# A Mamba-and-experts layer: a slot of its own for each step, and a state sum by accumulating transpositions

## The diff under test

Each step of a chunk (not only PE's jobs) gets an entry in a table of its engine, counted in slots from the chunk's own start, with other entries for the first and the last two chunks; the orders of steps on all engines change with it. `xn_t` gets a second buffer, `Y_RING` goes from 6 to 7 and `H_RING` from 12 to 8. In all chunks but the last, y is summed with tokens on the partitions: eight accumulating transpositions of `hc` per state (`is_transpose=True`) stand where two matmuls with the identity stood. The skip term D * u is made by ACT and transposed in too; at the end ACT copies y into `yz`, PE turns it back into `y_ps`, and DVE goes on as before. In the last chunk the sum stays as it was.

```diff
-C_RING, Y_RING, B_RING, BX_DVE_RING, BX_POOL_RING, H_RING = 4, 6, 2, 3, 2, 12
+C_RING, Y_RING, B_RING, BX_DVE_RING, BX_POOL_RING, H_RING = 4, 7, 2, 3, 2, 8
-SLOT = {"T0": 6, "R0": 7, "Z0": 8, "Z1": 8, "Z2": 9, "Z3": 10, "X0": 11, "D0": 12, "D1": 13, "--": 14,
-        "O0": 14, "A0": 17, "A1": 17, "P0": 18, "A2": 18, "A3": 18, "A4": 19, "M0": 19, "M1": 20,
-        "G0": 20, "M2": 20, "G1": 21, "G2": 21, "M3": 21, "G3": 22, "M4": 22}
+TENSOR = {"T0": 6, "R0": 7, "Z0": 10, "Z1": 11, "Z2": 11, "Z3": 11, "X0": 11, "D0": 11, "D1": 12, "--": 14, "A0": 17,
+          "A1": 18, "A2": 18, "A3": 18, "A4": 19, "M0": 20, "M1": 20, "G0": 20, "M2": 21, "G1": 22, "G2": 22, "M3":
+          22, "G3": 23, "M4": 23, "O0": 46, "O1": 46, "O2": 46, "O3": 47, "O4": 47, "OS": 49, "P0": 51}
+TENSOR_MORE = {"less1": 14, "less2": 15, "back": 39}
+VECTOR = {"stats": 4, "top": 8, "gate1": 10, "dt0": 14, "dt1": 15, "hid0": 21, "hid1": 21, "gated0": 21, "hid2": 21,
+          "gated1": 22, "gated2": 23, "hid3": 22, "gated3": 24, "hid4": 24, "yz": 40, "add": 52}
+SCALAR = {"norm": 6, "xnt": 7, "ratio": 9, "silu_xz": 10, "save": 11, "part1": 12, "part2": 15, "part3": 16, "soft0":
+          13, "soft1": 14, "skip": 17, "up0": 18, "up1": 19, "up2": 19, "up3": 19, "up4": 20, "silu_up": 20, "read_y":
+          39, "rows": 50}
+POOL = {"rstd": 4, "diff": 9, "gates": 10, "dtu0": 14, "dtu1": 15}
+SYNC = {"load_x": -9, "save_bc": 12, "residual": 37, "send": 54}
+WHEN_BEFORE_LAST = {"O0": 38, "O1": 40, "O2": 40, "O3": 40, "O4": 42, "OS": 42, "rows": 43, "P0": 43, "add": 44,
+                    "send": 45, "residual": 41}
+WHEN_LAST = {"O0": 28, "O1": 29, "O2": 30, "O3": 30, "O4": 31, "OS": 39, "rows": 38, "P0": 42, "add": 41, "send": 44,
+             "residual": 33}
-LOAD_B, SPREAD_B, BX, DECAY, SCAN, KEEP, LOAD_C, TIMES_C, SUM = 0, 0, -1, -3, -4, -4, -4, -5, -8
+LOAD_B, SPREAD_B, BX, DECAY, SCAN, KEEP, LOAD_C, TIMES_C, SUM = 2, 0, -1, -3, -4, -4, -4, -5, -8
...
+def turned(c):
+    return c < CHUNKS - 1
...
-        xn_t = sb("xn_t", [P, CHUNK])
+        xn_t = sb("xn_t", [P, 2, CHUNK])
+        skip = sb("skip", [P, KD, CHUNK])
...
+            def skip_term(c):
+                if c >= 1:
+                    act.wait_ge(s_sum, STATES * (c - 1) + 1)
+                for k in range(KD):
+                    nc.scalar.activation(skip[:, k], xz[:, c % 2, k], ACT.Copy, scale=d_par[:, k:k + 1]
+                                         ).then_inc(s_skip, 1)
+
+            def read_y(c):
+                if c >= 1:
+                    act.wait_ge(s_O, c)
+                act.wait_ge(s_sum, STATES * (c + 1))
+                nc.scalar.copy(yz[:], y_ps[:]).then_inc(s_yread, 1)
...
             def finish_y(c):
...
-                dve.wait_ge(s_sum, STATES * (c + 1))
+                if turned(c):
+                    dve.wait_ge(s_yback, c + 1)
+                else:
+                    dve.wait_ge(s_sum, STATES * (c + 1))
                 V.tensor_tensor(yz[:], y_ps[:], xz[:, c % 2, KD:], ALU.mult).then_inc(s_yz, 1)
...
+            def turn_tokens(src, first, last):
+                for t in range(NT):
+                    for k in range(KD):
+                        at = (t % 2) * INNER + k * P
+                        ins = mm(y_ps[:, t // 2, at:at + P], src[:, k, t * P:(t + 1) * P], ident[:],
+                                 start=first and t % 2 == 0 and k == 0, stop=last and t % 2 == 1 and k == KD - 1,
+                                 is_transpose=True, skip_group_check=True)
+                return ins
+
             def add_skip(c):
...
+                if turned(c):
+                    pe.wait_ge(s_skip, KD * (c + 1))
+                    turn_tokens(skip, True, False)
+                else:
+                    pe.wait_ge(s_diag, KD)
+                    for k in range(KD):
+                        mm(y_ps[:, k], d_diag[:, k], xz[:, c % 2, k], start=True, stop=False)
             def sum_states(c, s):
...
+                if turned(c):
+                    ins = turn_tokens(hc[:, g % Y_RING], False, s == STATES - 1)
+                else:
+                    for k in range(KD):
+                        ins = mm(y_ps[:, k], ident[:], hc[:, g % Y_RING, k], start=False, stop=(s == STATES - 1))
+                ins.then_inc(s_sum, 1)
+
+            def turn_back(c):
+                pe.wait_ge(s_yread, c + 1)
+                y_t = yz[:].rearrange("p k (h i) -> p (k h) i", h=2)
                 for k in range(KD):
-                    ins = mm(y_ps[:, k], ident[:], hc[:, g % Y_RING, k], start=False, stop=(s == STATES - 1))
-                ins.then_inc(s_sum, 1)
+                    for t in range(NT):
+                        ins = nc.tensor.transpose(y_ps[:, k, t * P:(t + 1) * P], y_t[:, t, k * P:(k + 1) * P], ident[:])
+                ins.then_inc(s_yback, 1)
```

More of the change, by code:

```diff
@@ L39 @@
 WARM = 18
-SLOT = {"T0": 6, "R0": 7, "Z0": 8, "Z1": 8, "Z2": 9, "Z3": 10, "X0": 11, "D0": 12, "D1": 13, "--": 14,
-        "O0": 14, "A0": 17, "A1": 17, "P0": 18, "A2": 18, "A3": 18, "A4": 19, "M0": 19, "M1": 20,
-        "G0": 20, "M2": 20, "G1": 21, "G2": 21, "M3": 21, "G3": 22, "M4": 22}
-SLOT_FIRST = {"T0": 6, "Z0": 8, "Z1": 8, "R0": 9, "X0": 11, "D0": 12, "D1": 13, "--": 14, "Z2": 15, "Z3": 15,
-              "A0": 17, "A1": 17, "A2": 18, "A3": 18, "A4": 19, "M0": 19, "M1": 20,
-              "G0": 20, "M2": 20, "G1": 21, "G2": 21, "M3": 21, "G3": 22, "M4": 22}
@@ L49 @@
-JOB_BANKS = 3
-LOAD_B, SPREAD_B, BX, DECAY, SCAN, KEEP, LOAD_C, TIMES_C, SUM = 0, 0, -1, -3, -4, -4, -4, -5, -8
[L53 to L67, removed]
@@ new lines @@
+POOL = {"rstd": 4, "diff": 9, "gates": 10, "dtu0": 14, "dtu1": 15}
+SYNC = {"load_x": -9, "save_bc": 12, "residual": 37, "send": 54}
+WHEN = {**TENSOR, **TENSOR_MORE, **VECTOR, **SCALAR, **POOL, **SYNC}
+OUT_JOBS = ["O0", "O1", "O2", "O3", "O4", "OS", "P0"]
+FRONT_JOBS = [job for job in TENSOR if job not in OUT_JOBS]
+TENSOR_FIRST = {"T0": 4, "Z0": 11, "Z1": 11, "R0": 6, "X0": 11, "D0": 14, "D1": 14, "--": 14, "Z2": 15, "Z3": 16}
+WHEN_FIRST = {**TENSOR_FIRST}
+FRONT_JOBS_FIRST = list(TENSOR_FIRST) + [job for job in FRONT_JOBS if job not in TENSOR_FIRST]
@@ L83, in real, with when @@
+WHEN_BEFORE_LAST = {"O0": 38, "O1": 40, "O2": 40, "O3": 40, "O4": 42, "OS": 42, "rows": 43, "P0": 43, "add": 44,
+                    "send": 45, "residual": 41}
+WHEN_LAST = {"O0": 28, "O1": 29, "O2": 30, "O3": 30, "O4": 31, "OS": 39, "rows": 38, "P0": 42, "add": 41, "send": 44,
+             "residual": 33}
+JOB_BANKS = 3
+LOAD_B, SPREAD_B, BX, DECAY, SCAN, KEEP, LOAD_C, TIMES_C, SUM = 2, 0, -1, -3, -4, -4, -4, -5, -8
 def real(c):
     return 0 <= c < CHUNKS
-def job_order():
[L89 to L99, removed]
+def when(c, step):
+    if c == 0 and step in WHEN_FIRST:
+        return WHEN_FIRST[step]
+    if c == CHUNKS - 2 and step in WHEN_BEFORE_LAST:
+        return WHEN_BEFORE_LAST[step]
+    if c == CHUNKS - 1 and step in WHEN_LAST:
+        return WHEN_LAST[step]
+    return WHEN[step]
@@ new lines, in due, with jobs_due @@
+def due(step, turn, slot):
+    return next((c for c in range(CHUNKS) if when(c, step) == (turn + 1 - c) * STATES + slot), None)
+def jobs_due(turn, slot):
+    return [(c, job) for jobs_of, jobs_of_first in ((FRONT_JOBS, FRONT_JOBS_FIRST), (OUT_JOBS, OUT_JOBS))
+            for c in range(CHUNKS) for job in (jobs_of_first if c == 0 else jobs_of)
+            if when(c, job) == (turn + 1 - c) * STATES + slot]
+def job_order():
+    return [(c, job) for turn in range(-1, CHUNKS + 2) for slot in range(STATES) for c, job in jobs_due(turn, slot)
+            if job not in ("O1", "O2", "O3", "O4", "OS")]
@@ L317, in mixed_layer_program @@
         s_sum = sem("summed")
+        s_skip = sem("skip_ready")
+        s_yread = sem("y_read_by_tokens")
+        s_yback = sem("y_turned_back")
         s_yz = sem("yz_ready")
@@ L329, in mixed_layer_program @@
         block = ctx.enter_context(nc.Block())
-        turns = range(-1, CHUNKS + 1)
+        turns = range(-1, CHUNKS + 2)
         @block.sync
@@ L393, in _ @@
             for turn in turns:
-                n = turn + 1
                 for slot in range(STATES):
@@ L401, in _ @@
                         load_b(d, s)
[L402 to L409, removed]
+                    if (c := due("send", turn, slot)) is not None:
+                        send(c)
+                    if (c := due("save_bc", turn, slot)) is not None:
+                        save_bc(c)
+                    if (c := due("load_x", turn, slot)) is not None and c >= 2:
+                        load_x(c)
+                    if (c := due("residual", turn, slot)) is not None:
+                        load_residual(c)
             sp.wait_ge(s_sent, 16 * CHUNKS)
@@ L486, in _ @@
                         bx(d, s)
[L487 to L493, removed]
+                    if (c := due("rstd", turn, slot)) is not None:
+                        inverse_deviation(c)
```

(143 more changed lines are left out.)

## The computation

```python
xn = layernorm(x)
xz = xn @ W_in + b_in;  x_proj, z = split(xz)           # 2 x 256 inner channels
u  = silu(x_proj)
Bm, Cm = split(u @ W_x + b_x)                           # 16 states each
dt = softplus(u @ W_dt + b_dt)
h  = h * exp(dt * A) + (dt * u) * B_t                   # scan over 2048 tokens, 256 channels x 16 states
y_t = sum_over_states(h * C_t) + D_param * u_t
y  = (y * silu(z)) @ W_out + b_out
# experts, H = 64: silu(xn @ w1) * (xn @ w3) @ w2; the two best of 8 weighted by gates, 2 shared added
out = x + y + routed + shared
```

## Baseline

| | before |
|---|---|
| median of 3 runs | 588.09 us (588.06 to 589.23) |
| profiled execution, its own time | 592.08 us |
| span of that execution | 590.3 us |
| PE busy | 520.0 us (88%), 1302 instructions |
| PEld busy | 223.9 us (38%) |
| DVE busy | 478.6 us (81%) |
| ACT busy | 358.8 us (61%) |
| POOL busy | 480.6 us (81%) |
| mean granted clock of PE | 0.932 |
| the chain that ended last | PE 44%, DVE 33%, issue 10%, ACT 10% |

### One profiled run, no edit

How to read it: one execution, slowest core, us unless ns; L and a number is a source line. 1 busy time by engine, 2 the same in 40 slices (tenths; PEclk the granted TensorE clock), 3 DMA queues, 4 the chain that set the end, 5 groups by cost and what they waited for, 6 DMA issues and landing times.

```text
span 590.3 us, 4982 instructions
## 1 busy us (share of the span) xinstructions
PE 520.0 (88%) x1302; PEld 223.9 (38%) x1302; DVE 478.6 (81%) x640; ACT 358.8 (61%) x559; POOL 480.6 (81%) x302
## 2 busy tenths in 40 slices
PE   7767999789988999889998999879998899976996
PEld 3322443334433344344443444333443434422442
DVE  1149898898959988698977989598986989699594
ACT  3684796648774595637856496736856377642340
POOL 2456899989997799959999699968999599955571
PEclk8786899898998899889998899999998899987999
DMA  6231133443245243433436232451344235331320
GB/s 161 76 107 55 58 107 107 136 106 96 83 120 142 54 113 107 131 84 89 113 101 158 75 97 84 119 137 62 108 103 142 54 98 121 103 111 38 93 84 18
DMA packets 46746, 58.27 MB, mean 99 GB/s; under 512 B 8702, under 2 KB 22270, under 8 KB 46718
## 3 DMA queue, kind: packets, MB, share of 16 engines
q1 hardware_dynamic: 45918, 57.94, 35.8%
q10 hardware_dynamic: 704, 0.02, 0.1%
q0 software_dynamic: 96, 0.00, 0.0%
HBM read 55.33 MB, written 2.62 MB: 98 GB/s over the span
## 4 chain that ended last, share of the span: by engine, by line
PE 44%; DVE 33%; issue 10%; ACT 10%; POOL 1%; POOLq 1%; DMA 1%; DVEq 0%
DVE h_ring L779 19%; PE y_ps L993 18%; PE job_ps L885 5%; DVE bx_dve L759 5%; PE job_ps L938 4%; DVE hid L745 4%; PE job_ps L928 3%; PE job_ps L926 3%; ACT hid L594 3%; PE job_ps L932 3%; PE job_ps L890 2%; DVE hid L750 2%; DVE yz L798 2%; ACT L594 2%; ACT L541 1%
## 5 line engine op out<-in xcount | busy, mean ns | idle before, releaser
L470 POOL TENSOR_TENSOR hc<-h_ring,c_sb 128x1024 f32<-128x1024 f32 x126 | 295.9, 2366 | 24.0 <-DVE h_ring L779 19.1
L612 ACT ACTIVATE decay_ps<-dt,a_neg 128x512 f32<-128x512 f32 x256 | 172.3, 686 | 161.8 <-DVE h_ring L779 161.2
L993 PE MATMUL y_ps<-hc,ident 128*128 128x512 f32 x512 | 247.6, 611 | 0.2 <-POOL hc L470 0.2
L460 POOL TENSOR_TENSOR bx_pool<-dtu,b_sb 128x1024 f32<-128x1024 f32 x60 | 141.7, 2362 | 18.5 <-DVE h_ring L779 17.0
L993 PEld LDWEIGHTS y_ps<-hc,ident 128*128 128x128 f32 x512 | 97.7, 194 | 117.2 <-issue 112.4
L779 DVE TENSOR_TENSOR_SCAN h_ring<-decay_ps,carry,bx_dve 128x512 f32<-128x512 f32 x104 | 127.1, 1264 | 9.1 <-ACT decay_ps L612 9.1
L779 DVE TENSOR_TENSOR_SCAN h_ring<-decay_ps,carry,bx_pool 128x512 f32<-128x512 f32 x88 | 107.4, 1261 | 4.2 <-ACT decay_ps L612 4.2
L759 DVE TENSOR_TENSOR bx_dve<-b_ps,dtu 128x1024 f32<-128x1024 f32 x68 | 81.6, 1201 | 17.1 <-PE b_ps L974 16.9
L943 PE MATMUL job_ps<-xn_t,w 128*128 128x512 f32 x80 | 47.3, 674 | 24.7 <-DVE hid L745 23.0
L745 DVE TENSOR_TENSOR hid<-job_ps,hid 128x512 f32<-128x512 f32 x40 | 27.2, 681 | 39.2 <-ACT hid L594 39.2
L926 PE MATMUL job_ps<-xn_t,w_in 128*128 128x512 f32 x64 | 43.1, 792 | 9.2 <-ACT xz L541 8.4
(11 more groups left out here) (88 smaller groups left out, 489.4 us busy)
## 6 DMA issues: line engine op xcount, KB each, us to landing
c_sb<-bc_rows SPq DMA_DIRECT2D x128, 256.0 KB, 3.5
b_sb<-bc_rows SPq DMA_DIRECT2D x60, 256.0 KB, 4.5
x_t<-in_L_attn_x_dram SPq DMA_DIRECT2D x8, 256.0 KB, 5.4
x_res<-in_L_attn_x_dram SPq DMA_DIRECT2D x8, 256.0 KB, 5.8
out_dram<-out_sb SPq DMA_DIRECT2D x8, 256.0 KB, 2.2
w<-in_L_ffn_routed_w_dram SPq DMA_DIRECT2D x3, 256.0 KB, 3.0
bc_rows<-bc_sb SPq DMA_DIRECT2D x8, 64.0 KB, 1.6
w_in<-in_L_attn_W_in_dram SPq DMA_DIRECT2D x1, 256.0 KB, 3.5
```

The lines of the kernel that those rows point to most:

```text
L460: pool.tensor_tensor(bx_pool[:, i % BX_POOL_RING], dtu[:, c % 2], b_sb[:, i % B_RING].unsqueeze(1).to_broadcast([P, KD, CHUNK]), ALU.mult) ...
L470: pool.tensor_tensor(hc[:, g % Y_RING], h_ring[:, :, g % H_RING], c_sb[:, g % C_RING].unsqueeze(1).to_broadcast([P, KD, CHUNK]), ALU.mult) ...
L612: nc.scalar.activation(decay_ps[:, k], dt[:, c % 2, k], ACT.Exp, scale=a_neg[:, k, s:s + 1]).then_inc(s_decay, 1)
L993: ins = mm(y_ps[:, k], ident[:], hc[:, g % Y_RING, k], start=False, stop=(s == STATES - 1))
```

## Forecast, written ahead of the run

PE was taken to bound the steady turns, 62.8 of 68 us busy, with POOL next at 60.6. Seven turns at 3.5 us less give 24.5 us, front and end 2: 588 - 26.5 = 561.5 us, between 545 and 582.

## Timing with the edit

Faster: a run takes 9.2% less time than it did.

| | before | after |
|---|---|---|
| median | 588.66 us (588.06 to 589.40, 4 runs) | 534.49 us (532.55 to 536.69, 4 runs) |
| ratio after / before | | 0.908, 95% interval 0.904 to 0.912 |
| span of the profiled execution | 590.3 us | 530.8 us |
| PE busy | 520.0 us (88%) | 430.7 us (81%), 1834 instructions |
| DVE busy | 478.6 us (81%) | 473.5 us (89%) |

The kernel became 54.2 us faster, 9.2%; 26.5 us had been forecast. DVE and POOL do nearly the same work as before in less time.

The account below looks back on a forecast made before the run.

Parts of the forecast that it names:

- front and end: Outside the steady turns: the faster front and the smaller backlog at the end give perhaps 2 us more.
- the price of the transpositions: State sum on PE: eight transpositions per state take about 0.88 us, where four matmul instructions took 1.72 us.
- whose work is the next floor: Steady turns: PE stops being the limit; POOL, its work unchanged, takes over at 60.6 us, DVE just behind.
- The step that failed: Steady turns: 64.5 us per chunk instead of 68, not the 61 of a full POOL; 24.5 us over seven.
- PE's relief: PE's work in the steady turns falls by about 13.4 us per chunk, from 62.8 to about 49.
- the wait for the silu: DVE's wait on the experts' silu, 4.7 us per chunk: new slots may shorten it; PE's slack alone does not remove it.
- The rival that was named: PE's clock: half its time at half clock makes 49 us about 74 per chunk, kernel about 630 us; slower: chance 0.15.

## Afterwards

### Why the prediction was right in its direction and wrong in its size

The prediction said: PE is the limit of the steady turns (62.8 of 68 us busy); the transposed sum takes 13.4 us per chunk off it; POOL takes over; the turn falls from 68 to 64.5 us, and front and end give 2 us more: 561.5 us, 545 to 582. Measured were 534.49 us, outside the range on the fast side.

**The main cause.** Two limits stood at nearly the same height, and each hid the other. PE was busy 62.7 us of a turn of 68.6; and DVE stood 39.2 us in all, 4.9 us in nearly every chunk, at the product with the experts' silu, which hung on ACT's own order. With the slots changed alone the kernel took 576.0 us, 12.7 less than before; with the transposed sum alone, 598.05 us, 9.4 more; with both, 534.49 us, 54.2 less. The turn of one chunk, from one table load before that silu to the next, went from 68.6 us to 67.8, to 69.7 and to 61.2 in these three kernels. (Against the runs of before on their own chip the two halves were -14.7 and +7.4 us.) The slots of the experts' steps alone, put back in the changed kernel, cost 39.8 us.

**Right: the price of the transpositions.** A state's eight were put at 0.88 us instead of 1.72; the trace has 0.87 us at full clock. PE's busy time fell by 89.3 us, where 7 x 13.4 = 94 were forecast.

**Right: whose work is the next floor.** POOL was to take over at 60.6 us; it is busy 61.69 us of 62, and the turn is 61.2 us. DVE is just behind, as was said, and the chain of waits lies on it (41%) and not on POOL (3%): the turn came down to POOL's work, but DVE was hardly seen waiting for it.

**The step that failed: "I expect 64.5 us per chunk instead of 68, not the 61 of a full POOL."** The prediction gave the whole gain to PE's relief and kept 3.5 us per chunk for waits that would stay. It named the wait for the silu and rightly said that PE's slack does not remove it; but it left open what the new slots do to it, and took nothing for it in the sum. The diff and the trace had the answer: `hid0`, the first of these products, goes from slot 20 to 21, one state's scan of 2.33 us and one `bx` (the product dt * u * B) of 1.20 us later on DVE, while the table load and the silu stay in their slot on ACT. That is 3.5 of the 4.9 us: with only the experts' group and the step `yz` moved 11.7 us of wait were left, 1.5 per chunk, and the turn was 65.0 us. The new slots also put the norm's statistics (about 1.2 us) and the residual's addition (0.7 us) into the slot just ahead of it. In the changed kernel the silu ends at 283.74 us and `hid0` starts at 283.88, with no wait; over the whole run 1.8 us are left of 39.2. No reserve of 3.5 us was left: the turn fell to 61.2 us, 7.4 less than 68.6, which is 52 us over the seven turns of the forecast's sum instead of 24.5.

**Wrong without being seen: what PE's relief is worth by itself.** It was to be 24.5 us. Alone it was a loss of 9.4: PE's busy time fell by 61 us, DVE waited the same 39.2 us for the silu, and 21.9 us more for the round of y over ACT and PE, with the copy, the turn back and DVE's product in one slot. With that product `yz` in slot 40 instead of 39, and the experts' group moved, 1.8 us of this wait were left. With the experts' group and yz moved the transpositions gave 16.6 us, with all new slots 41.5 us.

**Too small: front and end.** 2 us were put there. The table load before the second chunk's silu came 5.9 us earlier, and the stretch from the last chunk's to the end was 9.2 us shorter. These 15.1 us hold the seventh turn of the sum, 7.4 us; 7.7 are left for front and end. In the kernel before PE had a backlog at the last chunk, and DVE waited 6.85 us for a B (spread by PE) that stood behind it; after, the longest such wait there was 0.81 us.

**The rival that was named.** The clock was to make PE the limit again, with half of its time at half clock and 74 us per chunk. It did sink, to a mean of 0.881 with the transposed sum in the old order, and to 0.918 in the changed kernel (0.932 before). PE's free 9 to 13 us per chunk paid for it: no wait of DVE for PE grew by more than 1.3 us.

What stays open: the deeper ring for y, the shorter one for h and the second buffer of `xn_t` were in every changed kernel, so their own part was not measured. 21.7 us lie between the kernel with only the experts' group and yz moved (556.22 us) and the full change. They match four waits of DVE that shrank by 26.0 us, for ACT's decay, the silu, w3 and the turned output, but the slots behind them were not tried one by one, nor were the experts' group and yz moved apart from each other there. One that was, POOL's step after the top two, gave nothing (556.82 us).

### What to carry to other kernels

With three engines at 81 to 88% of the span, as here, neither relief was worth its own size alone: price each engine's wait per turn as a limit of its own, and ask of every move whether the others allow it. A wait of one engine for another whose own queue holds the missing time (here a table load and a silu) was cured here by moving the consumer behind one more step that is ready, not by speeding up a third engine. And the wait to go after is that of the engine which feeds the others: halving POOL's own wait for DVE gave nothing, while DVE's 39 us for ACT were worth 39.8 once PE was relieved; with PE's old work, moving the same steps and `yz` gave 16.2.

### What the runs showed of the hardware

Transpositions of f32 that accumulate into PSUM run one behind the other every 0.109 us at full clock and 0.22 us at half clock for 128x128 (eight in 0.87 and in 1.76 us in the changed kernel). Eight of them at half clock cost what the four matmul instructions that they replace cost at full clock (1.76 against 1.72 us), so a fall of the clock from the full to the half level takes back the whole saving.

A run of transpositions did not keep the clock from rising. From 239.44 to 244.43 us of the changed kernel PE ran nothing else, 32 of them; the granted clock was 0.50 when they began and full when they ended, as windows of its trace show (busy us of PE, PEld, DVE, ACT and POOL, then the granted clock, DMA share and GB/s):

```profile
234.00:238.00 4.00, 4.00 (x18) 3.53 (x17) 3.23 (x18) 1.23 (x2) 4.00 (x3) 0.50 0.77 248
239.40:241.00 1.60, 1.56 (x8) 1.56 (x9) 1.60 (x2) 0.39 (x1) 1.60 (x2) 0.50 0.00 0
242.00:244.00 2.00, 2.00 (x19) 2.00 (x18) 2.00 (x3) 0.89 (x3) 2.00 (x4) 0.89 0.68 252
244.00:250.00 6.00, 6.00 (x26) 3.33 (x25) 6.00 (x7) 5.33 (x8) 5.59 (x8) 1.00 0.25 89
```

The Trainium skill, "TensorE: Matmul & The Clock Gate", Part 4 (PE-mode transpose), says that transposing instructions do not count as work for the clock gate in the way that others do, and puts a 128x128 transposition of bf16 at about 275 ns in a kernel. The duration agrees, 273 ns in this trace on f32, though the starts are 0.109 us apart, and it is the starts that the sum needs. On the clock the measurement decides: it rose in a stretch of transpositions alone. Whether they weigh less than matmuls can't be told from this case. Before that stretch the clock had stayed at 0.50 from 234 to 238 us with PE busy throughout, on a mixture of both; and with the transposed sum in the old order the mean clock was 0.881 instead of 0.932, where PE also had more gaps.
